# Low parts of the first query layer's output: from VectorE to GpSimd in image 1

**Profile.** How to read it: one execution, slowest core, us unless ns; L and a number is a source line. 1 busy time by engine, 2 the same in 40 slices (tenths; PEclk the granted TensorE clock), 3 DMA queues, 4 the chain that set the end, 5 groups by cost and what they waited for, 6 DMA issues and landing times.

```text
span 1940.6 us, 31143 instructions
## 1 busy us (share of the span) xinstructions
PE 1896.3 (98%) x9734; PEld 1614.7 (83%) x9734; DVE 1193.6 (62%) x2293; ACT 901.3 (46%) x1338; POOL 884.3 (46%) x508
## 2 busy tenths in 40 slices
PE   4999999999999999999999999999999999999999
PEld 3678878888888888888878888888888888888888
DVE  8976666565656565655589666545455555555554
ACT  2754344444444444444468444444444444444444
POOL 1535334444444545444455553454545454545442
PEclk9999999999999999999999999999999999999999
DMA  6122155555454545455772222554444444444444
GB/s 247 53 78 86 38 132 129 132 122 139 110 146 103 146 103 146 108 141 118 219 246 81 82 81 60 120 128 112 123 108 121 106 124 103 124 105 122 116 119 124
DMA packets 221806, 232.79 MB, mean 120 GB/s; under 512 B 21696, under 2 KB 190912, under 8 KB 221760
## 3 DMA queue, kind: packets, MB, share of 16 engines
q1 hardware_dynamic: 221760, 232.23, 45.6%
HBM read 72.76 MB, written 25.17 MB: 50 GB/s over the span
## 4 chain that ended last, share of the span: by engine, by line
PE 90%; DVE 5%; issue 2%; SPq 2%; DMA 1%; ACT 0%; DVEq 0%; ACTq 0%
PE ps L918 52%; PE ps L1039 22%; PE ps L1044 12%; SPq L475 1%; DVE max_part L1543 1%; DVE x_lo L1232 1%; PE ps L1020 1%; PE ps L1054 1%; DVE e_img L1333 1%; DMA aff<-in_affine_dram 1%; DVE x_lo_odd L1232 1%; SPq L411 0%; DVE h_lo L1254 0%; PE ps L1027 0%; DMA pt_raw<-probs 0%
## 5 line engine op out<-in xcount | busy, mean ns | idle before, releaser
L327 POOL TENSOR_TENSOR pt_lo<-pt_raw,pt_hi 128x1024 fp32r<-128x1024 f32 x248 | 600.7, 2439 | 785.6 <-ACT pt_hi L737 785.6
L1368 DVE TENSOR_SCALAR_CACHE_REDUCE probs<-ps 128x512 f32<-128x512 f32 x512 | 350.7, 690 | 412.2 <-PE ps L918 403.3
L1039 PE MATMUL ps<-v_hl,pt_hi 128*128 128x512 f32 x1920 | 462.7, 393 | 0.0
L1381 DVE STREAM_TRANSPOSE probs<-probs 128x1024 f32<-128x1024 f32 x248 | 308.9, 1246 | 210.7 <-ACT probs L729 197.7
L737 ACT CAST pt_hi<-pt_raw 128x1024 fp32r<-128x1024 f32 x256 | 268.0, 1047 | 335.8 <-DMA pt_raw<-probs 228.3
L1039 PEld LDWEIGHTS ps<-v_hl,pt_hi 128*128 128x128 f32 x1920 | 353.1, 188 | 69.3
L918 PE MATMUL ps<-k_hi,q_hi 128*128 128x512 f32 x1024 | 399.6, 390 | 1.4 <-DVE probs L1368 1.4
L918 PE MATMUL ps<-k_lo,q_hi 128*128 128x512 f32 x1024 | 399.0, 390 | 0.0
L918 PE MATMUL ps<-k_hi,q_lo 128*128 128x512 f32 x1024 | 398.6, 389 | 0.0
L729 ACT ACTIVATE probs<-probs,neg_max 128x1024 f32<-128x1024 f32 x256 | 292.8, 1146 | 41.6 <-DVE neg_max L1393 41.6
L1044 PEld LDWEIGHTS ps<-v_hl,pt_lo 128*128 128x128 f32 x1920 | 246.2, 191 | 9.4
(11 more groups left out here) (170 smaller groups left out, 2286.2 us busy)
## 6 DMA issues: line engine op xcount, KB each, us to landing
pt_raw<-probs SPq DMA_DIRECT2D x1000, 128.0 KB, 2.7
x_res<-in_x_dram SPq DMA_DIRECT2D x92, 256.0 KB, 3.4
out_dram<-y_out SPq DMA_DIRECT2D x58, 256.0 KB, 2.5
x_blk<-in_x_dram SPq DMA_DIRECT2D x28, 512.0 KB, 3.8
x_img<-in_x_dram SPq DMA_DIRECT2D x16, 512.0 KB, 10.4
q_scratch<-lin SPq DMA_DIRECT2D x32, 256.0 KB, 2.1
q_raw<-q_scratch SPq DMA_DIRECT2D x64, 128.0 KB, 2.5
x_img<-in_x_dram SPq DMA_DIRECT2D x8, 1024.0 KB, 11.8
```

What stands on the lines that cost most here:

```text
L327: nc.gpsimd.tensor_tensor(pt_lo[:, at].rearrange("p m (a j) -> p m a j", a=NQ), pt_raw[:, c].rearrange("p a m j -> p m a j"), pt_hi[:, at] ...
L1039: nc.tensor.matmul(bank, pt_hi[:, place(c), k], v_hl[:, m], start=(m == 0), stop=False)
L1368: nc.vector.tensor_scalar(score_cols(j), ps[:, S_BANK + j % RING_S], SCALE, None, ALU.mult, ALU.max, accum_out=blk_max[:, j:j + 1]).then_i ...
L1381: nc.vector.transpose(probs[:, c].rearrange("p (r m j) -> p r m j", r=NQ, m=KT), probs[:, c + 1].rearrange("p (m r j) -> p r m j", r=NQ, m ...
```

**Old kernel.**

- median of 3 runs: 1944.84 us (1944.31 to 1948.2)
- the profiled execution: 1942.49 us, span 1940.6 us
- PE, PEld busy: 1896.3 us (98%), 1614.7 us (83%)
- DVE, ACT, POOL busy: 1193.6 us (62%), 901.3 us (46%), 884.3 us (46%)
- 60 to 70 us (query stage of image 1): PE 9.27, DVE 9.93, ACT 7.32, POOL 4.42 of 10 us
- 90 to 100 us (the same stage): PE 9.23, DVE 10.00, ACT 7.74, POOL 4.58 of 10 us

**Task.**

```python
def _proj(x, w, g, b):                       # 1x1 conv, affine, ReLU
    y = jnp.einsum('oc,bcn->bon', w, x)
    return jax.nn.relu(y * g[None, :, None] + b[None, :, None])

xf = _gn(x).reshape(b, c, n)                 # (2, 512, 4096)
g_vec = jnp.mean(jax.nn.softmax(xf, axis=2) * xf, axis=2)
kv_in = jnp.concatenate([broadcast(g_vec), xf], axis=1)
q = _proj(_proj(xf, q_w1, q_g1, q_b1), q_w2, q_g2, q_b2)
k = _proj(_proj(kv_in, k_w1, k_g1, k_b1), k_w2, k_g2, k_b2)
v = _proj(kv_in, v_w, v_g, v_b)
attn = jax.nn.softmax(jnp.einsum('bcn,bcm->bnm', q, k) * tc ** -0.5, axis=-1)
out = x + _proj(jnp.einsum('bnm,bcm->bcn', attn, v), o_w, o_g, o_b)
```

**Change tried.** In image 1 the low part of layer one's output is no longer made by VectorE's `q1_low` but by GpSimd's `h_low`, a function that GpSimd already uses in the key stage with the same operation on the same tiles. GpSimd runs it for block n - 2 behind its centring of block n, and for the last block ahead of its first centring of the key stage. In image 2 nothing changes.

```diff
@@ GpSimd, image(b, more_images)
                 for n in range(2, NBLK + 1):
                     pool.wait_ge(img_ready, b * NBLK + n % NBLK + 1)
                     x_high_rest(b, n, n % NBLK, x_hi_odd if n % 2 else x_hi)
+                    if more_images:
+                        h_low(b, n - 2)
                     if n == 3:
                         gain_values_weights(b)
+                if more_images:
+                    h_low(b, NBLK - 1)
                 for h in range(2):
                     centre(b, 1, h)
@@ VectorE, image(b, more_images)
                 for n in range(1, NBLK):
                     pair, c = divmod(2 * n - 2, NC)
-                    q1_low(b, n - 1)
+                    if not more_images:
+                        q1_low(b, n - 1)
                     dve.wait_ge(img_ready, b * NBLK + (n + 1) % NBLK + 1)
                     x_low_block(b, n + 1, (n + 1) % NBLK, *((x_hi, x_lo) if n % 2 else (x_hi_odd, x_lo_odd)))
...
-                q1_low(b, NBLK - 1)
+                if not more_images:
+                    q1_low(b, NBLK - 1)
                 pair_exponents(b)
```

**Predicted.** The prediction took VectorE to bound image 1's query stage: each pair costs about 2.5 us against 1.21 saved, net +1.3 us for five to six steps, so +7 us, giving 1951.5 us, range 1943 to 1957.

**Outcome.** Change in run time: +0.14%.

| | before | after |
|---|---|---|
| median of 20 runs | 1944.82 us (1940.87 to 1948.2) | 1947.62 us (1944.33 to 1950.88) |
| the profiled execution | 1942.49 us, span 1940.6 us | 1946.4 us, span 1944.6 us |

The ratio of after to before is 1.0014, with a 95% interval of 1.0008 to 1.002: slower by 2.8 us, and smaller than the 0.2% that the chances speak of.

What follows compares the result with a forecast made beforehand.

Steps and rivals of the forecast that it cites:

- VectorE sets the pace of the stage: Image 1's query stage: VectorE is busy nearly without a gap, TensorE waits; removing eight pairs gives back at most 9.7 us.
- GpSimd's product stops VectorE's two-tile work: Image 1's query stage: a GpSimd pair falling on VectorE's multiply and sum costs VectorE about 2.5 us, against 1.21 saved.
- GpSimd keeps its speed: Image 1's query stage: GpSimd's product loses no time beside VectorE's sum; a pair takes GpSimd 2.71 us.
- five to six steps would each lose 1.3 us: Image 1's query stage: sums and pairs move together, so full steps lose a net 1.3 us each, +7 us in all.
- The strongest way to the other side: Image 1's query stage: pairs fall mostly on the maximum, VectorE keeps most of 9.7 us, about 1938 us; faster 0.18.

Runs made afterwards that it cites:

- the run with one input: The changed kernel, with two GpSimd operations that read one tile (320 and 512 columns) in place of each two-tile product: 1947.11 us, ratio 1.0018.

**Why the prediction was right in direction and too high.**

The main cause: in image 1's query stage the product that GpSimd took over meets VectorE's operations with two inputs in the core's memory, and of the two one stands still while the other runs: a sum (VectorE's multiply and sum of the exponentials, two in each step) took 2.31 us instead of 1.21, and GpSimd's pair (its two products for one block) 4.36 us instead of 2.55. VectorE was relieved of 10.3 us of low parts and lost 12.2 us on other operations; the stage became 2.45 us longer, and the kernel went from 1944.82 to 1947.62 us (ratio 1.0014, 1.0008 to 1.002). With GpSimd's product cut to 8 of 512 columns, and all order and waits kept, the kernel took 1933.9 us (ratio 0.994). With the product added and VectorE's work left as it was, it took 1953.9 us (ratio 1.0048). With GpSimd clearing tiles for as long as the product took, but reading nothing, it took 1935.92 us (ratio 0.9954). The prediction gave a chance of 0.66 to a slowdown beyond 0.2%, and 0.16 to a change within 0.2%, which is what came.

- That VectorE sets the pace of the stage, so that its time is the stage's time, held. With GpSimd's product cut to 8 columns, the first product with the global vector, which ends the stage, began at 111.28 us, before at 120.14 us: most of what VectorE gave up came back.
- That GpSimd's product stops VectorE's two-tile work held, and was the cause. It had been read from one place of the trace before: a sum of 2.72 us instead of 1.21 beside a product of GpSimd. The Trainium skill's page "SBUF — State Buffer" (section "Who interferes with whom") says that a VectorE instruction with two inputs there contends with a GpSimd instruction that reads, that one which only writes does not contend, and that a reduction never does. The traces agree on all three: sums of 2.31 us beside the product, 1.22 us beside the clearing, and a maximum of 2.28 us with and without the product.
- That GpSimd keeps its speed failed. It did so in the one case that was read, where its product had begun first. In the changed kernel a pair that met the sums took 4.36 us instead of 2.55. The same section of the Trainium skill's page "SBUF — State Buffer" says that the order of issue decides who blocks. The trace of the changed kernel agrees for that pair: it began 0.23 us behind the first sum and waited, and the second sum, behind GpSimd's first product, waited in its turn. The run in which GpSimd scaled one tile doesn't agree (last section).
- The step that failed, and made +7 us where +2.8 was measured, is that five to six steps would each lose 1.3 us because the sums and GpSimd's pair move together. ScalarE's order hangs on the end of the first sum alone: in each of six steps its next exponential began 0.2 us behind it. So ScalarE moves along only with what VectorE loses before that point. A pair that began at about the time of the first sum also stretched the second sum (2.31 us) and the low part of the input (4.12 us instead of 2.73); ScalarE went on meanwhile, and its next high part led VectorE's sum by 3.3 us instead of 2.1, so that the next pair fell on the maximum, which itself loses nothing. In this trace pairs on the sums (52.28, 73.49 and 92.99 us) and pairs on the maximum (63.27, 81.95 and 102.69 us) took turns. From one start of the input's low part to the next, three of six steps became 1.0 to 1.7 us longer and the other three 0.1 to 0.3 us shorter: 61.38 us together against 58.18 before, 0.53 us a step and not 1.3.
- What had been left out cost time as well: pairs on the maximum reached past its end and held up an exponent bias of 4 elements, which took 1.33, 1.34 and 0.70 us instead of 0.16. The number of elements doesn't matter to the one that waits; it waits for the whole instruction of the other. With two products of 16 elements that waited in the same way these small operations lost 5.0 us. So the right direction was in part luck: the sums, from which the prediction had its price, and the low parts of the input lost 7.2 us together, and against the 10.3 us given back that alone would have made the kernel some 3 us faster (an estimate from these sums).
- The strongest way to the other side, that the pairs fall mostly on the maximum and the time is 1938 us, was not what came, since three of the pairs met the sums and those on the maximum still held up the exponent biases. Its time was near the best case: with the product cut to 8 columns, or replaced by clearing, the kernel took 1934 to 1936 us.

**What to carry to other kernels.**

Before work is moved from VectorE to idle GpSimd, list which of VectorE's operations will run beside it and how many tiles of the core's memory each reads. Beside operations with two inputs a GpSimd product isn't free: it gave back here 12.2 us for 10.3 us taken, although GpSimd had the time and TensorE waited for its result only once in the stage, for 0.3 us. Place it beside reductions, or work that reads one tile, and look for the small two-input operations behind them; and price the meeting step by step, since the stretch itself moves the next meeting.

**What was not expected of the hardware.**

An operation of 4 elements took 1.34 us because a GpSimd product of 512 columns was running; two of 16 elements took 1.04 and 1.22 us in the same way.

Who loses seemed to depend on the form of GpSimd's operation. Its product took turns with VectorE. Its one-input scaling didn't: beside two sums that ran back to back at 1.22 and 1.23 us, one scaling of 512 columns took 2.68 us where it takes 0.78 alone. These are the lines of VectorE and then GpSimd in the run with one input:

```profile
60.39 1.22 DVE L1344 SCALAR_TENSOR_TENSOR e_img<-e_img,x_img 128x1024 f32<-128x1024 f32 x1
...
61.53 1.23 DVE L1344 SCALAR_TENSOR_TENSOR e_img<-e_img,x_img 128x1024 f32<-128x1024 f32 x1
...
60.64 2.68 POOL L294 TENSOR_SCALAR h_lo<-lin,unit,neg_mean 128x512 fp32r<-128x512 f32 x1
```

The scaling ended 0.6 us behind the second sum, which had begun 0.9 us after it. Why VectorE didn't yield between the two sums there, and did yield to the product, no run here shows.
